# VectorE's choice of two for the routed stage, placed after the copy of the turned output instead of before the normalising, in the last attention of an eight-layer kernel

### What does this kernel compute?

```python
# x: (64, 128, 256); ctx: (64, 128, 256)
x = x + tanh(g_ffn[2]) * L2_ffn(layernorm(x))
x = x + tanh(g_xattn[3]) * L3_xattn(layernorm(x), ctx, ctx, mask)
x = x + tanh(g_ffn[3]) * L3_ffn(layernorm(x))      # 32 experts, 2 MB of weights each

def L2_ffn(xf):
    probs = softmax(xf @ gate_w.T)                 # 10 choices: 8 experts, 2 empty
    weights, selected = top_k(probs, 2)
    tw = weights * (selected < 8)
    nw = tw / where(tw.sum() > 0, tw.sum(), 1)
    ew = nw @ one_hot(selected, 8)
    z = einsum('td,erd->ter', xf, lora_A)          # rank 16: 8 * 16 = 128 columns
    return xf @ base_w.T + base_b + 2 * einsum('ter,te,eor->to', z, ew, lora_B)

def L3_xattn(q, k, v, mask):                       # 16 heads of 16
    scores = where(mask == 0, -inf, qh @ kh.T / 4)
    return (softmax(scores) @ vh) @ Wo.T + bo
```

### What does the change do?

In the steps of the last attention that normalise (1 and later), `five_weigh` is issued behind the copy of the turned output and ahead of the update of `x`. In step 0, which normalises nothing, it comes behind the copy of the values. No operation is added, removed or resized, and the other engines' programs are as they were.

```diff
@@ attention_dve, step(b, s) @@
-                if a == 3 and exists(b):
-                    five_weigh(dve, b + 3)
                 if beside and not exists(b):
                     tern_add(dve, k)
                 if exists(b - 1):
                     normalise(b - 1, o)
...
+                if a == 3 and b == 0:
+                    five_weigh(dve, b + 3)
                 if exists(b - 1):
                     dve.wait_ge(S["oT_done"], N(b))
                     wait(dve, S["y_done"], N(b) - 2)
                     dve.tensor_copy(oT[:, o, :, :], ps[:, 7, 0:D].rearrange("p (k n) -> p k n", k=KT))\
                        .then_inc(S["oT_ready"], 1)
+                    if a == 3 and exists(b):
+                        five_weigh(dve, b + 3)
                     dve.wait_ge(S["y_done"], N(b))
                     wait_bias(dve, st, b - 1)
                     dve.scalar_tensor_tensor(xs(b - 1), ps[:, 4, 0:D], gate(st), xs(b - 1), ALU.mult, ALU.add)\
```

### What does the profiler show before the change?

One profiled execution on the slowest core, in us unless ns is written; L12 is line 12 of the kernel. 1 busy time (PEld: TensorE's weight loads), 2 busy tenths in 40 slices (PEclk: granted clock), 3 DMA queues, 4 the chain that ended last, 5 costly groups with the idle time before them and its releaser, 6 DMA issues.

```text
span 738.7 us, 16266 instructions; the slowest of 8 cores (726.6 to 738.7 us)
## 1 busy us (share of the span) xinstructions
PE 620.9 (84%) x6550; PEld 451.3 (61%) x6550; DVE 399.0 (54%) x941; ACT 277.4 (38%) x524; POOL 244.9 (33%) x347
## 2 busy tenths in 40 slices
PE   6999896898988999899998978989977975565657
PEld 5777774676865658777776767777856432222224
DVE  2778883587875212677766847786764321111112
ACT  1545543146544223445454423465553221111110
POOL 2165347313853312334343424221014431111111
PEclk9999998599998999999999988999998995677768
DMA  7990000000030000000000008700050999999981
GB/s 217 278 317 5 1 2 0 1 2 1 1 115 1 0 1 0 2 3 2 2 3 2 4 1 270 302 1 3 1 228 14 320 342 349 344 346 348 335 302 65
DMA packets 12074, 83.66 MB, mean 113 GB/s; under 512 B 3392, under 2 KB 4800, under 8 KB 7360
## 3 DMA queue, kind: packets, MB, share of 16 engines
q1 hardware_dynamic: 8128, 80.65, 32.1%
q0 software_dynamic: 2560, 1.06, 0.6%
q10 hardware_dynamic: 1312, 0.92, 0.5%
HBM read 79.99 MB, written 1.05 MB: 110 GB/s over the span
## 4 chain that ended last, share of the span: by engine, by line
PE 51%; DMA 18%; DVE 14%; issue 9%; ACT 5%; POOL 3%; ACTq 0%; DVEq 0%; POOLq 0%
DMA weights_early<-in_experts 10%; DMA expert_slot<-in_experts 6%; PE ps L1311 4%; PE ps L868 4%; PE ps L1869 4%; PE ps L1858 4%; PE ps L932 4%; PE ps L940 4%; DVE nm L1148 3%; PE ps L981 3%; DVE probs L1153 2%; PE ps L2082 2%; PE ps L1257 2%; ACT wide L1456 2%; PE ps L2101 2%
## 5 line engine op out<-in xcount | busy, mean ns | idle before, releaser
L2184 DVE COPY o_part<-ps 128x256 f32<-128x256 f32 x32 | 13.6, 425 | 118.6 <-PE ps L2101 116.3
L2050 POOL DMA_DIRECT2D o_all<-o_part x64 | 32.1, 506 | 121.7 <-DVE o_part L2184 121.5
L1148 DVE TENSOR_REDUCE nm<-ps 128x8 f32<-128x1024 f32 x48 | 58.5, 1219 | 18.2 <-PE ps L932 18.1
L932 PEld LDWEIGHTS ps<-kT,qm 32*128 32x128 f32 x768 | 48.4, 192 | 21.6 <-issue 21.6
L1153 DVE TENSOR_TENSOR probs<-ps,nm 128x1024 f32<-128x1024 f32 x48 | 58.8, 1224 | 1.7
L932 PE MATMUL ps<-kT,qm 32*128 32x128 f32 x768 | 57.8, 290 | 0.0
L940 PE MATMUL ps<-const,probs 128*128 128x128 f32 x384 | 53.1, 285 | 4.6 <-ACT probs L1057 4.5
L302 POOL TENSOR_TENSOR veps<-mv,const 128x1 f32<-128x1 f32 x48 | 11.0, 229 | 137.5 <-DVE mv L297 130.0
L1057 ACT ACTIVATE probs<-probs 128x1024 f32<-128x1024 f32 x48 | 49.7, 1056 | 15.1 <-DVE probs L1153 15.0
L940 PEld LDWEIGHTS ps<-const,probs 128*128 128x128 f32 x384 | 45.9, 147 | 8.4 <-ACT probs L1057 7.0
L1110 ACT COPY probs<-ps 128x1024 f32<-128x1024 f32 x48 | 47.9, 1027 | 7.4 <-PE ps L940 7.0
(11 more groups left out here) (276 smaller groups left out, 1425.9 us busy)
## 6 DMA issues: line engine op xcount, KB each, us to landing
weights_early<-in_experts SPq DMA_DIRECT2D x12, 2048.0 KB, 27.3
expert_slot<-in_experts SPq DMA_DIRECT2D x8, 2048.0 KB, 41.0
wide<-in_experts SPq DMA_DIRECT2D x3, 2048.0 KB, 35.4
weights_mid<-in_experts SPq DMA_DIRECT2D x3, 2048.0 KB, 37.4
after_slot<-in_experts SPq DMA_DIRECT2D x3, 2048.0 KB, 41.5
groups_slot<-in_experts SPq DMA_DIRECT2D x3, 2048.0 KB, 45.3
weights_early<-in_weights SPq DMA_DIRECT2D x1, 2377.5 KB, 25.8
weights_early<-in_weights SPq DMA_DIRECT2D x1, 2180.0 KB, 17.2
```

Source lines behind the costliest of these rows:

```text
L932: last = pe.matmul(ps[:, g, j * P:(j + 1) * P], qm[rows, s, j % 2, j // 2, :], kT[rows, s, j // 2 % KEY_TILES[a], :], start=False, stop=Tr ...
L1148: dve.tensor_reduce(most, scores, AX.X, ALU.max).then_inc(S["max_done"], 1)
L2050: eng.dma_start(o_all[CT * t + e:CT * t + e + 1, :, :], o_part[CT * t:CT * t + NB, i:i + 1, :])\
```

### What were the times without the change?

| what | us |
|---|---|
| time, median of 3 runs | 739.15 (737.65 to 744.13) |
| the profiled execution's own time | 741.97 |
| span of its slowest core, core 1 | 738.7 |
| spans of the 8 cores | 726.6 to 738.7 |
| PE busy in the span | 620.9 (84%) |
| DVE busy | 399.0 (54%) |
| ACT busy | 277.4 (38%) |
| POOL busy | 244.9 (33%) |

### What was expected?

The prediction took TensorE as the limit in the last attention's steps, with one 1.32 us wait in each of four; 739.15 - 4 x 1.32 (5.3) = 733.9 us, range 730.5 to 738.0.

### What happened to the run time?

New time over old: 0.9914, so faster.

| | before | after |
|---|---|---|
| median of 20 runs, us | 742.96 | 736.95 |
| lowest of them, us | 737.65 | 733.48 |
| after over before (95% interval) | | 0.9914 (0.9893 to 0.9935) |
| profiled execution, own time, us | 741.97 | 738.6 |
| span of its slowest core, us | 738.7 (core 1) | 736.1 (core 7) |

The ratio is 6.4 us of 742.96, with an interval of 4.8 to 7.9 us. The kernel before, timed again in turn with the changed one, has a median of 742.96 where its first three runs gave 739.15, so the difference is taken from the ratio and not from the two levels. The ratio compares the runs taken in turn and leaves out a slower state of the chip, with a lower granted clock on the cores of one die, in which one of the 20 runs of before and five of the 20 after were counted.

A forecast was written before the change was run, and what follows sets the result against it.

The forecast's parts named there:

- The hole closes: Last attention, four steps: TensorE's 1.32 us wait for normalised heads vanishes, heads being normalised by about 482.6; 5.3 us in all.
- VectorE's slack: VectorE's waits in a last-attention step, 1.32 us ahead of the update and 0.46 us ahead of the next maximum.
- The feared case: Last attention: the slack does not hold the choice's 2.55 us; four steps lose about 0.8 us each, 742 us.
- Step 0 loses nothing: Last attention's first step: moving its choice of two was claimed to cost no time.
- The sum: Last attention: four closed TensorE waits of 1.32 us each, 5.3 us gained in all.
- the range: Whole kernel's predicted time: between 730.5 and 738.0 us, around 733.9 us.
- The end follows: After the last attention, last-stage choice and expert-weight stream come forward by the same amount: 739.15 - 5.3 = 733.9 us.

### Why was the prediction right?

**The main cause.** Ahead of the change VectorE made the choice of two, 2.55 us, before it normalised the heads that TensorE turns (transposes) next, and TensorE, out of other work, stood idle for 1.32 us in each of steps 1 to 4 (a step is one batch entry). With the choice behind the copy of the turned output the wait is gone, and these four steps take 52.1 us on a core at full clock where they took 57.1. The kernel became 6.4 us faster, ratio 0.9914 (0.9893 to 0.9935).

**The hole closes.** The prediction said that without the choice ahead of them the normalised heads would be ready before TensorE asked for them. They were, by 0.56 us (ready at 484.82, turned at 485.38), and TensorE is busy for 12.91 of 13.00 us of such a step.

**It is the place that counts, on both sides.** The prediction argued that the choice is free between the copy of the turned output and the update of `x`, because VectorE waits there for the projection anyway. With the choice right behind the normalising, ahead of the copies, TensorE waited 1.40 us for the copy instead, a step took 14.45 us, and the time was that of before (ratio 0.9998). With the choice one place later, behind the update, VectorE stood idle for the projection and TensorE waited 1.08 us for the choice's own result; a step took 14.18 us and the time again was that of before (0.9991). In the changed place the result comes 0.7 us before TensorE turns it, where the prediction had estimated 0.5.

**VectorE's slack holds.** The feared case was that choice, update and statistics would push the next maximum back and cost about 0.8 us in each of four steps. The maximum does start behind the scores now (at 489.89, with no wait for TensorE), but the intervals between steps fell by 1.0 to 1.6 us and none grew. As the prediction said, VectorE catches up where it waits for ScalarE's copy of the routing's scores: there it still waits 0.45 us in such a step (core 7), where it waited 0.72 in the kernel before (core 1):

```profile
491.83 0.48 DVE L542 SCALAR_TENSOR_TENSOR x_all<-ps,scalars,x_all 128x256 f32<-128x256 f32 x1 [0.72 <-ACT f_in L466]
```

**Step 0 loses nothing, and gains nothing.** With the choice of step 0 alone put back to its old place the kernel took 737.37 us, ratio 0.9936 (0.9908 to 0.9964), and the interval from step 0 to step 1 stayed at 12.7 us: at its end VectorE waits for the scores either way, 2.15 us with the choice put back and 1.70 in the changed kernel.

**The sum was 4 x 1.32 = 5.3 us; the steps gave 5.0.** The measured gain, 4.8 to 7.9 us, holds both. The forecast time of 733.9 us lies 3 us below the measured 736.95 because it started from 739.15, the median of three runs, where the kernel before took 742.96 when it was timed again; that the range held the time all the same is in part luck. Between TensorE's turnings of the choice's result three intervals shrank by about 1.3 us each (14.33 to 13.02), the fourth by 1.07 (14.10 to 13.03), all on core 3. In that fourth interval TensorE now waits 0.30 us at the scores of step 5, for ScalarE's copy of the turned probabilities, as the timeline of core 7 after the change shows it:

```profile
513.87 0.59 PE L928 MATMUL ps<-given_q,ident_b 128*128 128x512 bf16 x2 [0.30 <-ACT probs L1110]
```

**The end follows.** The prediction carried the whole gain through the loads of the experts' weights to the end. From the start of the last update of this attention to the end of the core's span it took 179.8 us before and 178.8 after, as means of eight cores, so nothing was given back; the 1.0 us between them is within the spread of the experiments' kernels, 178.1 to 179.5. Seen from the other side, with the choice made 2.4 us longer in its old place the kernel took 759.02 us: the four steps were longer by 17.7 us, more than 4 x 2.4 because the clock fell as well, and the whole by 16.2 (12.2 to 20.2).

**What stays open.** The steps account for 5.0 of the measured 6.4 us. The interval, 4.8 to 7.9, holds 5.0, and with only step 0 put back the gain was 4.8 us (2.7 to 6.8), so the remaining 1.4 us need no cause; no run shows one. A single profile can't settle it: TensorE's clock falls for a stretch around step 0 or 1 on two cores of eight in the profile of before and on six in that of after, which moves a step by 1.4 to 1.7 us, and the mean start of the attention differs by 3.3 us between the two profiles, ahead of anything that was changed. All these stretches come ahead of the choice of step 1, and with the choice of step 0 put back there were six again, so neither part of the change is shown to cause them.

### What carries over to other kernels?

Where one engine stands idle for another, look at what the other did just before: short chained work whose result is wanted late belongs behind the work whose result is wanted now. Then look for the wait into which it fits, and check both neighbours, since one place earlier only moved the hole to the next result that TensorE waits for, and one place later made a hole of its own. The gain of a step was the idle time removed, 1.3 us, and not the length of the work moved, 2.55 us.

### What did the runs show of the hardware that was not expected?

A longer hole cost more than its own length. In the kernel before, with holes of 1.32 us, the granted clock stayed at 1.00 through steps 2 to 4. With the choice lengthened and holes of 3.77 us it was 0.50 behind the hole, and most steps took 18.0 to 19.4 us where hole and work make 16.8. With the choice behind the update, seven cores of eight had one step, of those that wait 1.08 us for its result, in which the clock fell as well and that took 15.84 us instead of 14.18, 1.66 us more. With holes of 3.77 us it was down behind all four waits of core 1, but not behind the first such wait of cores 0 and 6, whose step took the 16.77 us of hole and work alone.

The Trainium skill, "TensorE: Matmul & The Clock Gate", section "HAM oscillation — how this bites in real kernels", describes bursts of matmuls that start at the lower clock again after each wait. The lengthened choice agrees with it for 30 of its 32 waits (four on each core), with 0.50, that is 1.2 of 2.4 GHz, in the stretch behind them; the fall behind a hole of 1.08 us is one that the section does not show. Why only some of these holes were followed by a fall is not settled by the runs.
